# Dense key weights masked in PSUM before the exponential, and gathered rows folded in halves on VectorE

### What is the reference?

```python
q = (x @ Wq_pk).reshape(b, n, P, HEADS, DIM_KEY).transpose(2, 0, 1, 3, 4)
sim = jnp.einsum('pbnhd,pkhd->pbnhk', q, pk_keys)          # P = 2 sides, 64 keys each
scores, idx = jax.lax.top_k(sim, PK_TOPK)                   # 16 of each side
index = (idx0[..., :, None] + idx1[..., None, :])           # 256 candidates of 4096 rows
score = (scores[0][..., :, None] + scores[1][..., None, :])
final_scores, pk_idx = jax.lax.top_k(score, FINAL_TOPK)     # 16 rows
final_scores = jax.nn.softmax(final_scores, axis=-1)
k = jnp.einsum('bnhk,bnhkd->bnhd', kv_scores, keys_table[ind])
v = jnp.einsum('bnhk,bnhkd->bnhd', kv_scores, values_table[ind])
# then causal attention of 8 heads over k and v
```

### Which lines change?

The mask of the dense weights moves in front of the exponential. For a chunk, TensorE first sums the ranks into bank 1; ScalarE turns them into `away` = relu(256 x 17 - 256 x ranks), a bf16 tile that is 0 where the rank sum is 17 or more and at least 256 elsewhere; TensorE adds three parts of the log weights and, by a fourth matmul with minus the identity, -`away` into bank 2; ScalarE's exponential of that is the masked weight, ready for the table's matmul. VectorE has no part in the chunks. In the units of batches 1 to 7 VectorE adds rows 8 to 15 of a unit to rows 0 to 7 in place, one instruction of 128x1024 elements, and TensorE adds up 8 rows instead of 16. The units of batch 0 stay as they were. The buffers `xc` and `sq` of the routing's norm now lie in `look`, the scratch tile of the routing.

```diff
--- before.py
+++ after.py
@@ -55,6 +55,7 @@
 CHUNK = P
 CHUNKS = NKEY * NKEY // CHUNK
 TABS, PER_TAB = 4, 2
+AWAY = 256.0
 UNITS0 = TPB * HEADS
 UNITS = TPB * GATHER
 DENSE_PREP = DENSE + TPB * DENSE + 1
@@ -68,6 +69,7 @@
 NORM_STEPS = 3
 WEIGH_AT = [0.0, 0.15, 0.3, 0.45]
 TURN_AT = 0.2
+FOLD_AT = 0.7
 ATTEND_STEPS = HEADS + 5
 GATES_STEPS, OUT_STEPS, EXPERTS_STEPS = 10, 2, 12
 
@@ -174,6 +176,9 @@
         dcnt = sb("dcnt", [P, TPB, DENSE, 2, TOPK], BF16)
         dsum = sb("dsum", [P, DENSE, WIDE])
         lnz = sb("lnz", [P, DENSE])
+        away = sb("away", [P, S], BF16)
+        minus_idb = sb("minus_idb", [P, P], BF16)
+        away_from = sb("away_from", [P, 1])
         k_now = sb("k_now", [P, HEADS * D])
         kT = sb("kT", [P, 2, 4, S])
         val = sb("val", [P, 2, TPB, HEADS, D])
@@ -210,12 +215,15 @@
         wgT = mwork[:, 0:4, :]
 
 
-        def norm_set(tag):
+        def norm_set(tag, xc, sq):
             return dict(
-                xc=sb(f"xc_{tag}", [P, TPB, D]), sq=sb(f"sq_{tag}", [P, TPB, D]),
+                xc=xc, sq=sq,
                 s=sb(f"s_{tag}", [P, TPB]), v=sb(f"v_{tag}", [P, TPB]), y0=sb(f"y0_{tag}", [P, TPB]),
                 t=sb(f"t_{tag}", [P, TPB]), r=sb(f"r_{tag}", [P, TPB]), l=sb(f"l_{tag}", [P, TPB]))
-        NR, NM = norm_set("r"), norm_set("m")
+
+        in_look = [look[:, TPB * D * i:TPB * D * (i + 1)].rearrange("p (j d) -> p j d", d=D) for i in range(2)]
+        NR = norm_set("r", *in_look)
+        NM = norm_set("m", sb("xc_m", [P, TPB, D]), sb("sq_m", [P, TPB, D]))
         xt4 = dtu[0:D, :]
         lg = sb("lg", [P, TPB, EXP])
         lmax = sb("lmax", [P, TPB, 8])
@@ -267,14 +275,14 @@
         fsum_in, lnz_in, dense_ready = sem("fsum_in"), sem("lnz_in"), sem("dense_ready")
         sT_ps, sT_top, sT_sb = sem("sT_ps"), sem("sT_top"), sem("sT_sb")
         hot_in, rank_ps, rank_sb = sem("hot_in"), sem("rank_ps"), sem("rank_sb")
-        L_ps, E_in, X_ps, W_in = sem("L_ps"), sem("E_in"), sem("X_ps"), sem("W_in")
+        X_ps, away_in, L_ps, W_in = sem("X_ps"), sem("away_in"), sem("L_ps"), sem("W_in")
         acc_ps, acc_sb, v_ps, v_sb = sem("acc_ps"), sem("acc_sb"), sem("v_ps"), sem("v_sb")
         tab_in = [sem(f"tab_in{i}") for i in range(TABS)]
         wg_in = sem("wg_in")
         picked, shifted, exped, ids_ready = sem("picked"), sem("shifted"), sem("exped"), sem("ids_ready")
         landed = [sem(f"landed{i}") for i in range(SLOTS)]
         routed = sem("routed")
-        weighed, w_ready = sem("weighed"), sem("w_ready")
+        weighed, folded, w_ready = sem("weighed"), sem("folded"), sem("w_ready")
         summed, kv_sb, kT_ps, kT_sb = (sem(x) for x in ("summed", "kv_sb", "kT_ps", "kT_sb"))
 
         aq_ps, aq_sb = sem("aq_ps"), sem("aq_sb")
@@ -360,7 +368,7 @@
         def schedule(eng, all_tokens, hand_over, sums, route_norm, route, dense, attend, gates, direction, mix_out, experts,
                      load_wg, store):
 
-            weigh, add_up, turn_kT = sums
+            weigh, fold, add_up, turn_kT = sums
 
             def route_tile(t):
                 yield from route(t // TPB, t % TPB)
@@ -424,6 +432,7 @@
                     if u > 0 and u % 2 == 0:
                         of = (b, j, hd // 2 - 1) if hd > 0 else (b, j - 1, n // 2 - 1)
                         chores.append((TURN_AT, lambda: turn_kT(*of)))
+                    chores.append((FOLD_AT, lambda: fold(b, j, hd)))
                     chores.append((1.0, lambda: add_up(b, j, hd)))
                     weave(lines, u, chores)
                 turn_kT(b, TPB - 1, n // 2 - 1)
@@ -717,11 +726,15 @@
             def add_up(b, j, hd):
 
                 m = unit(b, j, hd)
-                pe.wait_ge(weighed, m + 1)
+                if opening(b):
+                    pe.wait_ge(weighed, m + 1)
+                else:
+                    pe.wait_ge(folded, m - UNITS0 + 1)
                 pe.wait_ge(*bank0_free[0])
-                for k in range(TOPK):
+                n = TOPK if opening(b) else TOPK // 2
+                for k in range(n):
                     last = mm(bank[0][:, 0:2 * D], idf[:], rows[:, slot_of(b, j, hd), k, :],
-                              start=(k == 0), stop=(k == TOPK - 1))
+                              start=(k == 0), stop=(k == n - 1))
                 last.then_inc(summed, 1)
                 bank0_free[0] = (kv_sb, m + 1)
 
@@ -786,35 +799,35 @@
                                   start=(r == 0), stop=(r == TOPK - 1))
                     last.then_inc(rank_ps, 1)
 
+                def sum_ranks(h, c):
+                    n = passes(b, h) * CHUNKS + c
+                    if c == 0:
+                        pe.wait_ge(rank_sb, passes(b, DENSE))
+                        pe.wait_ge(sT_sb, passes(b, DENSE))
+                        if h > 0:
+                            pe.wait_ge(v_sb, passes(b, h))
+                    else:
+                        pe.wait_ge(away_in, n)
+                    mm(bank[1][:, :], pick[:, CHUNK * c:CHUNK * c + CHUNK], rank[:, h, :], start=True,
+                       stop=True).then_inc(X_ps, 1)
+
+                def sum_keys(h, c):
+                    n = passes(b, h) * CHUNKS + c
+                    if c > 0:
+                        pe.wait_ge(W_in, n)
+                    for i in range(3):
+                        mm(bank[2][:, :], pick[:, CHUNK * c:CHUNK * c + CHUNK], part[:, h, i, :], start=(i == 0), stop=False)
+                    pe.wait_ge(away_in, n + 1)
+                    mm(bank[2][:, :], minus_idb[:], away[:], start=False, stop=True).then_inc(L_ps, 1)
+
                 def add_rows(h, c):
                     g = c // PER_TAB
+                    pe.wait_ge(W_in, passes(b, h) * CHUNKS + c + 1)
                     pe.wait_ge(tab_in[g % TABS],
                                (b - 1) * (32 * DENSE * CHUNKS // PER_TAB // TABS)
                                + 32 * (h * (CHUNKS // PER_TAB // TABS) + g // TABS + 1))
                     mm(bank[3][:, :], tab[:, g % TABS, c % PER_TAB, :], weight[:, c % 2, :],
                        start=(c == 0), stop=(c == CHUNKS - 1)).then_inc(acc_ps, 1)
-
-                def chunk(h, c):
-
-                    n = passes(b, h) * CHUNKS + c
-                    if c == 0:
-                        pe.wait_ge(sT_sb, passes(b, DENSE))
-                        pe.wait_ge(rank_sb, passes(b, DENSE))
-                        if h > 0:
-                            pe.wait_ge(v_sb, passes(b, h))
-                    if 1 <= c <= CHUNKS:
-                        pe.wait_ge(E_in, n)
-                        mm(bank[1 + (c - 1) % 2][:, :], pick[:, CHUNK * (c - 1):CHUNK * c], rank[:, h, :],
-                           start=True, stop=True).then_inc(X_ps, 1)
-                    if c >= 2:
-                        pe.wait_ge(W_in, n - 1)
-                    if c < CHUNKS:
-                        for i in range(3):
-                            last = mm(bank[1 + c % 2][:, :], pick[:, CHUNK * c:CHUNK * c + CHUNK], part[:, h, i, :],
-                                      start=(i == 0), stop=(i == 2))
-                        last.then_inc(L_ps, 1)
-                    if c >= 2:
-                        add_rows(h, c - 2)
 
                 def turn_values(h):
                     v = slice(D * (1 - h), D * (1 - h) + D)
@@ -831,8 +844,12 @@
                             spread_ranks(*divmod(s - DENSE - 1, TPB))
                     else:
                         h, c = divmod(s - DENSE_PREP, HEAD_STEPS)
-                        if c < CHUNKS + 2:
-                            chunk(h, c)
+                        if 1 <= c <= CHUNKS:
+                            sum_keys(h, c - 1)
+                        if c < CHUNKS:
+                            sum_ranks(h, c)
+                        if 2 <= c <= CHUNKS + 1:
+                            add_rows(h, c - 2)
                         elif c == CHUNKS + 3:
                             turn_values(h)
                     yield
@@ -1007,7 +1024,7 @@
                     yield
                 yield
 
-            schedule(pe, all_tokens, lambda t, parity: None, (weigh, add_up, turn_kT), route_norm, route, dense, attend,
+            schedule(pe, all_tokens, lambda t, parity: None, (weigh, lambda b, j, hd: None, add_up, turn_kT), route_norm, route, dense, attend,
                      gates, direction, mix_out, experts, lambda b: None, lambda b: None)
 
 
@@ -1139,11 +1156,18 @@
 
             def dense(b, lo, hi):
 
+                def put_away(h, c):
+
+                    n = passes(b, h) * CHUNKS + c
+                    act.wait_ge(X_ps, n + 1)
+                    act.wait_ge(L_ps, n)
+                    ac(away[:], bank[1][:, :], ACT.Relu, bias=away_from[:, 0:1], scale=-AWAY).then_inc(away_in, 1)
+
                 def expo(h, c):
                     n = passes(b, h) * CHUNKS + c
                     act.wait_ge(L_ps, n + 1)
                     act.wait_ge(acc_ps, n + (TABS * PER_TAB - 1))
```

(30 more changed lines are left out.)

### What does the profiler show before the change?

The page is one execution under the profiler, slowest core; times in us unless marked ns, Lnnn a source line. Parts: engine busy times, 40 slices in busy tenths (PEclk is TensorE's granted clock), DMA queues, the critical chain, the costliest instruction groups (busy, mean ns, idle before and its releaser), DMA issues.

```text
span 4810.4 us, 61865 instructions
## 1 busy us (share of the span) xinstructions
PE 3743.3 (78%) x17581; PEld 2369.9 (49%) x17781; DVE 3107.0 (65%) x10821; ACT 2148.1 (45%) x6166; POOL 3242.3 (67%) x3222
## 2 busy tenths in 40 slices
PE   4698889995789668966798578967896788867656
PEld 3344555463456445644465345634564545545523
DVE  4466676569866788568865986678756742463165
ACT  1345454463545445543455354544454444543321
POOL 1277675477777777777777777777777777777700
PEclk9899889997989789887989798978988898877766
DMA  1011111121222212221222122211222122211200
GB/s 25 17 51 51 47 51 44 45 74 47 54 60 74 55 51 61 72 60 47 58 71 65 47 56 60 76 53 50 62 71 60 54 60 72 59 49 52 59 1 1
DMA packets 240284, 255.21 MB, mean 53 GB/s; under 512 B 183521, under 2 KB 184193, under 8 KB 239938
## 3 DMA queue, kind: packets, MB, share of 16 engines
q0 software_dynamic: 102400, 209.92, 15.7%
q1 hardware_dynamic: 129090, 31.86, 3.0%
q10 hardware_dynamic: 8448, 9.44, 0.6%
HBM read 249.93 MB, written 1.05 MB: 52 GB/s over the span
## 4 chain that ended last, share of the span: by engine, by line
PE 31%; DVE 27%; POOL 23%; issue 10%; ACT 4%; DVEq 4%; DMA 0%; another core or an unknown queue 0%; POOLq 0%; ACTq 0%
POOL rows L614 22%; PE bank L723 6%; DVE mwork L1762 5%; PE bank L690 4%; PE bank L678 4%; PE bank L794 3%; PE bank L813 3%; DVE mwork L1768 3%; ACT rows L1095 2%; DVE xzg L1716 2%; DVEq L1760 2%; DVE mwork L1759 1%; PE bank L993 1%; PE bank L854 1%; DVE look L1589 1%
## 5 line engine op out<-in xcount | busy, mean ns | idle before, releaser
L614 POOL DMA_INDIRECT rows<-in_kv_table,ids_now x3200 | 3222.1, 1007 | 1252.7 <-issue 979.1
L1095 ACT ACTIVATE rows<-rows,w_ring 128x128 f32<-128x128 f32 x3200 | 1003.0, 393 | 212.0 <-DMA rows<-in_kv_table,ids_now 211.3
L723 PEld LDWEIGHTS bank<-rows,idf 128*128 128x128 f32 x6400 | 797.6, 204 | 88.8 <-issue 73.2
L723 PE MATMUL bank<-rows,idf 128*128 128x128 f32 x6400 | 807.1, 288 | 17.8 <-ACT rows L1095 12.3
L1641 DVE SCALAR_TENSOR_TENSOR weight<-bank,weight 128x512 f32<-128x512 f32 x448 | 309.2, 690 | 570.6 <-remote 303.9
L794 PE MATMUL bank<-weight,tab 128*128 128x512 f32 x896 | 505.3, 648 | 9.8 <-DVE weight L1641 9.4
L1146 ACT ACTIVATE weight<-bank 128x512 f32<-128x512 f32 x448 | 265.5, 593 | 504.2 <-PE bank L794 474.7
L813 PE MATMUL bank<-part,pick 128*128 128x512 bf16 x1319 | 407.3, 420 | 88.5 <-DVE weight L1641 73.2
L1238 ACT ACTIVATE mwork<-dt,negA 128x512 f32<-128x512 f32 x256 | 183.5, 718 | 479.5 <-DVE mwork L1762 368.9
L1102 ACT ACTIVATE k_now<-bank 128x64 f32<-128x64 f32 x200 | 44.6, 223 | 733.9 <-PE bank L723 733.9
L944 PE MATMUL bank<-mwork,idf 128*128 128x512 f32 x512 | 318.7, 709 | 53.1 <-DVE mwork L1768 50.0
(11 more groups left out here) (302 smaller groups left out, 5852.5 us busy)
## 6 DMA issues: line engine op xcount, KB each, us to landing
rows<-in_kv_table,ids_now POOLq DMA_INDIRECT x3200
tab<-in_kv_table SPq DMA_DIRECT2D x448, 64.0 KB
mwork<-in_W_gT ACTq DMA_DIRECT2D x8, 1024.0 KB, 5.4
out<-h ACTq DMA_DIRECT2D x8, 128.0 KB, 2.0
xzg<-in_ids_by_feature SPq DMA_DIRECT2D x1, 512.0 KB, 3.6
eW<-in_L_ffn_W SPq DMA_DIRECT2D x2, 256.0 KB
wqpk<-in_L_ffn_Wq_pk SPq DMA_DIRECT2D x2, 128.0 KB
wq<-in_L_ffn_Wq SPq DMA_DIRECT2D x2, 128.0 KB
```

Source lines behind the costliest of these rows:

```text
L614: pool.indirect_dma_start(rows[:, slot, k, :], None, A["kv_table"], bass.IndirectOffsetOnAxis(ap=ids_now[:, parity, c:c + 1], axis=0),).th ...
L723: last = mm(bank[0][:, 0:2 * D], idf[:], rows[:, slot_of(b, j, hd), k, :], start=(k == 0), stop=(k == TOPK - 1))
L1095: last = ac(rows[:, slot, k, :], rows[:, slot, k, :], ACT.Copy, scale=w_ring[:, t % RING, c:c + 1])
```

### What were the times without the change?

| | before |
|---|---|
| time, median of 3 runs | 4815.82 us (4814.89 to 4818.2) |
| profiled execution: own time / span | 4812.27 us / 4810.4 us |
| TensorE busy | 3743.3 us, 78% |
| VectorE busy | 3107.0 us, 65% |
| ScalarE busy | 2148.1 us, 45% |
| GpSimd busy | 3242.3 us, 67% |
| granted TensorE clock, mean | 0.86 |
| GpSimd idle before a gather until TensorE's sum (L723), whole span | 158.7 us in 56 waits |
| the same from 700 to 1500 us / from 1500 to 4300 us | 99.1 us / 50.6 us |
| TensorE, bf16 128x512 matmuls of L813 | 407.3 us busy for 1319 recorded |

### What was predicted before the run?

The prediction took GpSimd's gathers to bound the kernel from 1500 to 4300 us. It summed 4816 us, plus 85 of added gather time, less 55 of slot waits, to 4846 us, range 4770 to 4905 us.

### Faster or slower?

Slower: a run takes 1.6% more time than it did.

The changed kernel takes 4893.59 us (median of 4 runs, 4882.98 to 4895.95) beside 4816.25 us for the kernel before on the same chip (median of 4 runs, 4814.89 to 4818.2). The ratio is 1.0158, with a 95% interval from 1.0145 to 1.0171: slower by 77 us. The profiled execution has a span of 4889.9 us, 79.5 us more than before.

A forecast was written before the change was run, and what follows sets the result against it.

The forecast's parts named there:

- one pair: GpSimd's gather beside VectorE's two-input SBUF tensor_tensor of 1.15 us: 1.69 us, 0.75 us longer than the 0.94 us when left alone.
- That the removed work would give nothing: 1500 to 4300 us: work other engines lose can win back little more than GpSimd's 50.6 us of waits for TensorE.
- the steady stretch: From 1500 to 4300 us, where GpSimd's gathers were said to bound the kernel, with VectorE, TensorE and ScalarE not the limit.
- The added gather time: GpSimd's gathers beside VectorE's folds: 0.3 to 0.75 us for each of 168 folds, 50 to 126 us, about 85 us.
- The slot waits given back: GpSimd's 158.7 us of waits for TensorE shrink by 55 us, as sums are shorter and gathers come later.
- the gather term: The gather time added by 168 folds on VectorE, about 85 us in the middle.
- the forecast of +30 us: Whole kernel: 4816 us plus 85 us of gather time less 55 us of slot waits, 4846 us, slower by 0.6%.
- the two terms: On GpSimd: added gather time, forecast at 85 us, and slot waits, of which 55 us were to be taken back.
- the opening part: Much of the slot waits outside the steady stretch was placed in the opening batch, whose units keep 16 matmuls.

### Why the prediction had the direction right and the size too small

**The main cause.** The fold is a VectorE instruction with two inputs from SBUF, and it holds up GpSimd's gathers, which pace the kernel: in the kernel before, 3222.1 us of gathers and 979.1 us of gaps behind them fill 4201 of the 4810 us. With the fold replaced by a reduction of the same length that reads one input from SBUF, at the same place and with the same semaphores (it leaves the upper eight rows out of the sums), the gathers took 3208.5 us in all instead of 3286.7, and the kernel 1.0034 times the time of before instead of 1.0158 times (4830.4 us beside 4812.8, and 4893.6 beside 4816.2). So some 60 of the 77 us by which the change is slower hang on the second input. Adding one instruction with two SBUF inputs and 1024 elements per unit to the kernel before, linked to nothing, made it slower by 103 us (4915.9 us), 88.2 us of which is gather time; with a reduction of one input in its place it was slower by 53 us (4868.3 us), and gather time stayed within 2 us of before.

**How a gather is held up.** The prediction read it off one pair: a gather of 1.69 us beside a 1.15 us tensor_tensor. The trace after is more exact: 150 gathers begin inside a fold, and 142 of them end about 0.82 us after the fold's end, against 0.94 us in all when left alone. So the later in the fold a gather begins, the less it is lengthened. The selection that was given up did nothing of the kind: it reads one operand from PSUM, and of 205 gathers that began inside one in the kernel before none took over 1.0 us. Nor did a reciprocal of 3.35 us that reads one input from SBUF and writes 512 elements to SBUF: none of 96, so it is not the writing that holds a gather. Gathers begun inside other instructions with two SBUF inputs were held in the kernel before as well: 171 of 214 inside a scan of 1.23 us took over 1.0 us.

The Trainium skill states this as a lock: by "SBUF — State Buffer", section "Who interferes with whom", a VectorE instruction with two SBUF inputs contends with a GpSimd instruction that reads SBUF, and whichever issues second blocks until the first is done. The ends of the gathers agree with that. The other direction does not show: 101 folds began while a gather had been running for 0.15 us or more, and each took 1.21 to 1.23 us, no longer than the others. The same section reports that a tensor_tensor was not seen to stall a DMA issued by GpSimd. Here the measurement says otherwise: the fold is a tensor_tensor, the gathers are indirect DMAs issued by GpSimd with their row numbers in SBUF, and 112 of 150 took over 1.0 us. The section also says that a tensor_reduce never contends on this chip, and the runs agree: 155 gathers began inside the reduction, none above 1.0 us.

**That the removed work would give nothing: right in its outcome.** The prediction said that VectorE, TensorE and ScalarE were not the limit in the steady stretch, so that neither the selection taken from VectorE nor the relu pass given to ScalarE would count. With the fold taken back and the mask left in front of the exponential the kernel took 4811.7 us beside 4812.8 us, ratio 0.9997 (0.9987 to 1.0006), with VectorE busy 272 us less and ScalarE 249 us more. As a statement on VectorE it was too wide: there is a stretch in every batch where VectorE is the limit, as shown below. Two sizes were off without counting in the time. The sums gave back 288 us of TensorE's time, not 340; a matmul of theirs took 301 ns on average, 288 before, and the mean granted clock was 0.829, 0.860 before. The relu pass costs 307.0 us, not 265. The fold's length was forecast at 1.24 us (the rate it was taken from gives 1.23) and came out at 1.22.

**The added gather time: right in kind, somewhat too large.** The prediction put 0.3 to 0.75 us on each of 168 folds, 85 us in the middle. The gathers grew by 64.6 us over before (3222.1 to 3286.7), 0.38 us per fold, and those that began inside a fold account for 65 us. In 18 of the 168 folds no gather began before VectorE's next instruction, and a gather that began late in a fold was lengthened little or not at all.

**The slot waits given back: the step that failed.** The prediction took 55 of the 158.7 us back in which GpSimd waited for TensorE to free a slot, because the sums are shorter and gathers come later. They grew by 11.1 us instead, to 169.8. That is 66 us worse than forecast. Less the 20 us by which the gather term was too large, it leaves 46 us, which is what lies between the forecast of +30 us and the 76 us that the two terms came to (79.5 us of span, 77 us of time). Two things were overlooked.

First, the sums are shorter but must wait for VectorE. TensorE stood idle for 158.9 us in front of sums because the fold had not been done.

Second, the long waits behind the opening batch lie where VectorE itself is the limit, and the selection that the change takes away does not run there. Around the longest wait of one such batch, VectorE of the kernel before was busy 65.46 of 70 us, with scans, rank tables, top-k and reciprocals. VectorE's busy time and costliest groups in that stretch of the kernel before, then TensorE's sum of one unit (32 matmuls in the trace, 16 after the change) and the gather after the wait:

```profile
core 0: us, PE busy (x) PEld busy (x) DVE busy (x) ACT busy (x) POOL busy (x), PEclk, DMA share, GB/s
2702.00:2772.00 70.00, 43.22 (x219) 28.21 (x220) 65.46 (x173) 18.73 (x50) 48.53 (x43) 0.73 0.15 41
...
L1762 DVE TENSOR_TENSOR_SCAN mwork<-mwork 128x512 f32<-128x512 f32 x11 | 13.5, 1225 | 1.0
L1635 DVE TENSOR_TENSOR weight<-weight,dcnt 128x1024 bf16<-128x1024 bf16 x14 | 9.0, 688 | 0.5
L1631 DVE TENSOR_TENSOR weight<-key_no,didx 128x1024 bf16<-128x1024 bf16 x14 | 9.0, 684 | 0.2
...
2763.68 4.56 PE L723 MATMUL bank<-rows,idf 128*128 128x128 f32 x32
...
2769.05 1.79 POOL L614 DMA_INDIRECT rows<-in_kv_table,ids_now  x1 [8.24 <-PE bank L723]
```

No selection is among the instructions of the 70 us. The sum waited for nothing of its own; it stood in TensorE's fixed list behind matmuls for the scan and the rank tables, which had waited 12.5 us for VectorE between 2740 and 2770 us. The same stretch after the change has two folds in it, VectorE busy 65.91 of 70 us, and the wait at its end is 16.11 us. The sum there waits for a fold, and the fold stood in VectorE's list without idle time before it:

```profile
2738.00:2808.00 70.00, 39.34 (x186) 24.21 (x188) 65.91 (x171) 18.39 (x49) 41.94 (x39) 0.73 0.13 37
...
L1492 DVE TENSOR_TENSOR rows<-rows 128x1024 f32<-128x1024 f32 x2 | 2.4, 1222 | 0.1
...
2801.98 1.22 DVE L1492 TENSOR_TENSOR rows<-rows 128x1024 f32<-128x1024 f32 x1
...
2803.25 3.78 PE L736 MATMUL bank<-rows,idf 128*128 128x128 f32 x16 [1.04 <-DVE rows L1492]
...
2807.84 0.95 POOL L623 DMA_INDIRECT rows<-in_kv_table,ids_now  x1 [16.11 <-PE bank L736]
```

In four batches in turn the longest slot wait was 8.1, 8.2, 8.2 and 8.9 us before and 14.9, 13.1, 16.1 and 11.1 us after. The runs separate the two halves. With the mask moved but no fold these four were 5.6 to 6.8 us, and all slot waits 145.9 us: that half gives back 13 us, not 55. With the fold added and the selection left on VectorE all slot waits were 178.3 us. A reduction per unit on VectorE, linked to nothing, raised them from 158.7 to 211.6 us and the time from 4815.6 to 4868.3 us: 204 us of VectorE's time, and a drain behind each, cost 53 us of slot waits, although VectorE is idle for a third of the span. The time taken from VectorE and the time given to it were of unlike worth: 309 us of selection brought nothing in time, and with 204 us of one-input reductions in the folds' place the kernel stayed 18 us above before.

In the opening part, 700 to 1500 us, where the prediction expected little, the slot waits stayed: 99.1 before, 96.7 us after.

**What stays open.** The price of VectorE's time and that of the held gathers do not add up (53 us with one input, 103 us with two, of which 88.2 us is gather time); that a late gather hides a slot wait would explain it and was not tested. How the 18 us that are left above before with the one-input reduction divide between VectorE's time, its link in the chain of a unit and TensorE's lower clock was not separated. Placing the fold where VectorE has room was not tried.

### What carries over to other kernels?

Where gathers issued by GpSimd pace a kernel, look at the operands of VectorE's instructions before their length: here an instruction with two inputs from SBUF cost 0.38 us of gather time each, and one of the same length with one input cost none. Price time given to an engine and time taken from it by the stretches in which they lie, not by its share of the whole span: an engine that idles a third of the time can still be the limit in one stretch of every batch. And a wait is not recovered by making the last step of its chain shorter when the change puts another engine into that chain.

### What did the runs show of the hardware?

The mean granted TensorE clock went down where the fold or its one-input replacement took matmuls out of the sums: 0.860 before and 0.829 after, 0.826 with the fold added to the kernel before, and 0.836 with the reduction in the fold's place. With the mask moved and all sums kept, which makes more matmuls than before, it was 0.868, and 0.857 and 0.856 with an instruction added on VectorE alone. These are means over the two levels, 1.2 and 2.4 GHz. The clock is not the main cause: the kernel with an unlinked two-input instruction kept its clock (0.857) and lost 103 us, and the one with the reduction in the fold's place had the lower clock (0.836) and lost 18. It can lengthen a slot wait a little: the sum at 2803.25 us above ran wholly at the lower level and took 3.78 us, where one at 2200.76 us, at the upper level, took 2.05.

The two-input instruction linked to nothing cost 88.2 us of gather time against 63.1 us for the fold added to the kernel before, for the same 168 instructions of 1.22 us. It did not itself hold the gathers more: those begun inside it were lengthened by 71 us, those begun inside the fold by 74. The rest lies with VectorE's other instructions, first the scans, inside which gathers were lengthened by 95 us in the one and 80 in the other (84 before). Why their overlap with the gathers shifted so was not shown.
